# FFN's transposed halves in two PSUM banks, its second product and the heads' weighted values issued in halves

### Which function is being tuned?

```python
x = _layernorm(x + _L0_attn_ref(x, ...))     # 16 heads with ALiBi
x = _layernorm(x + _L0_xattn_ref(x, ...))
x = _layernorm(x + _L0_ffn_ref(x, ...))      # quantised FFN
x = _layernorm(x + _L1_attn_ref(x, ...))     # Fourier
x = _layernorm(x + _L1_xattn_ref(x, ...))    # 16 heads, quantised projections
x = _layernorm(x + _L1_ffn_ref(x, ...))      # 8 experts, top 2, and a shared one

def _L0_ffn_ref(x, W1, B1, W2, B2):
    X1_q, sX1 = quantize_rowwise(X1)
    X2 = gelu(int8_matmul_dequant_bias(X1_q, W1_q.T, sX1, sW1, B1))
    X2_q, sX2 = quantize_rowwise(X2)                     # 1024 columns
    return int8_matmul_dequant_bias(X2_q, W2_q.T, sX2, sW2, B2)

# in both attentions with heads
probs = softmax(scores)
out = einsum('bhij,bjhd->bihd', probs, v)
```

### What does the change do?

The FFN's two transposed halves go to two banks, 2 and 3, so that `turned_1` no longer waits until ScalarE has taken `turned_0` out. Y moves from bank 3 to the first 256 columns of bank 2, the bank of the first half; so `turned_0` of a tile now waits for the residual sum of the tile before, which reads Y. The second product is issued as two steps of four matmuls, each waiting for its own half of `ht` only. `weighed` of the attentions with heads is issued as two steps of eight matmuls in the same way. The other new steps (`k`, `queries`, `gate_up_end`, `scaled`) cut existing steps in two, with the second part due right after the first.

```diff
-        (ALIBI, "weighed"): (25.6, 35.8, 45.7, 54.1),
+        (ALIBI, "weighed"): (25.6, 25.64, 35.8, 35.84, 45.7, 45.74, 54.1, 54.14),
-        (FFN, "projected"): (72.8, 82.2, 86.1, 93.7),
+        (FFN, "projected"): (72.8, 72.84, 82.2, 82.24, 86.1, 86.14, 93.7, 93.74),
-        (CROSS, "weighed"): (112.1, 122.1, 134.1, 158.6),
+        (CROSS, "weighed"): (112.1, 112.14, 122.1, 122.14, 134.1, 134.14, 158.6, 158.64),
...
         if part == "weighed":
-
-            e.wait_ge(s.p_out, 2 * (base + u + 1))
-            e.wait_ge(s.v_out, base + u + 1)
...
+            u, half = divmod(t, 2)
+            p = u % 2
+            e.wait_ge(s.p_out, 2 * (base + u) + half + 1)
+            if half == 0:
+                e.wait_ge(s.v_out, base + u + 1)
...
-            for n in range(8):
+            for n in range(4 * half, 4 * half + 4):
                 for bt in range(2):
                     m = e.matmul(O[64 * bt:64 * bt + 64, n], s.pt[:, n, 64 * bt:64 * bt + 64],
                                  k.vb[:, p, bt, :, n, :], start=True, stop=True)
-            m.then_inc(s.weighed, 1)
+            if half:
+                m.then_inc(s.weighed, 1)
...
-    HB, HT, XT, Y = ps[:, 0:2, :], ps[:, 2, :], ps[:, 0, 0:D], ps[:, 3, 0:D]
-    k.left[ph] = {0: (s.pre, NT), 1: (s.pre, NT), 2: (s.ht_out, 2 * NT), 3: (ln.sum, count(ph, NT - 1))}
+    HB, HT, XT, Y = ps[:, 0:2, :], (ps[:, 2, :], ps[:, 3, :]), ps[:, 0, 0:D], ps[:, 2, 0:D]
+    k.left[ph] = {0: (s.pre, NT), 1: (s.pre, NT), 2: (ln.sum, count(ph, NT - 1)), 3: (s.ht_out, 2 * NT)}
...
         def half_turned(half):
             e.wait_ge(s.h_rounded, u + 1)
-            if past(2 * u + half):
-                e.wait_ge(s.ht_out, 2 * u + half)
+            if half and past(u):
+                e.wait_ge(s.ht_out, 2 * u)
+            if half == 0 and past(u):
+
+                e.wait_ge(ln.sum, count(ph, u - 1))
             for n in range(NF // 2):
                 at = (half * NF // 2 + n) * P
-                m = e.transpose(HT[:, n * P:(n + 1) * P], wide[:, p, at:at + P], k.ident)
+                m = e.transpose(HT[half][:, n * P:(n + 1) * P], wide[:, p, at:at + P], k.ident)
             m.then_inc(s.h_turned, 1)
...
         if part == "projected":
...
-            e.wait_ge(s.ht_out, 2 * (u + 1))
-
-            if past(u):
-                e.wait_ge(ln.sum, count(ph, u - 1))
-            for n in range(NF):
+            u, half = divmod(u, 2)
+
+            e.wait_ge(s.ht_out, 2 * u + half + 1)
+            for n in range(half * NF // 2, (half + 1) * NF // 2):
                 m = e.matmul(Y, ht[:, n, :], k.w2q[:, n, :], start=(n == 0), stop=(n == NF - 1))
-            m.then_inc(s.y_done, 1)
+            if half:
+                m.then_inc(s.y_done, 1)
```

More of the change, by code:

```diff
@@ L161 @@
             145.9, 150.1, 154.8),
+        ("split", "scaled"): (11.35, 16.95, 22.75, 30.45, 32.65, 33.95, 37.65, 38.85, 41.45, 44.65, 52.65, 57.55, 58.95, 60.75, 67.85, 68.75, 69.65, 78.35, 79.65, 82.05, 92.25, 93.85, 101.35, 102.25, 113.75, 117.65, 123.95, 124.75, 144.25, 145.95, 150.15, 154.85),
+        (CROSS, "queries"): (100.15, 112.55, 121.95, 134.55),
     },
@@ L295 @@
         ("prepare", "ffn_spread"): (42.1,),
+        (ALIBI, "k"): (5.35, 11.85, 21.55, 32.25),
+        (EXPERTS, "gate_up_end"): (125.05, 125.95, 132.25, 133.15, 135.35, 137.65, 138.75, 140.05, 140.95, 142.95, 144.35, 145.45, 148.35, 150.55, 153.55, 154.45, 156.15, 160.35, 161.25, 162.55, 163.45, 164.75, 167.45, 168.35, 169.65, 172.25, 173.15, 174.45, 176.65, 177.75, 180.15, 181.05, 182.85, 183.75, 185.05, 185.95, 187.35, 189.55, 190.45, 193.05, 193.95, 196.55, 197.85, 198.75, 201.45, 202.75, 203.65, 205.05),
     },
@@ L653, in scalar @@
     def scalar(e, part, i):
-        e.wait_ge(w_in[i % STAGED], 16 * (i // STAGED + 1))
+        if part == "high":
+            e.wait_ge(w_in[i % STAGED], 16 * (i // STAGED + 1))
         staged = we[:, i % STAGED, :]
-        nc.scalar.activation(k.w_hi[:, i * EC:(i + 1) * EC], staged, ACT.Copy, scale=W_SCALE).then_inc(s_scaled, 1)
-        nc.scalar.activation(staged, staged, ACT.Copy, scale=W_SCALE).then_inc(s_scaled, 1)
+        if part == "high":
+            nc.scalar.activation(k.w_hi[:, i * EC:(i + 1) * EC], staged, ACT.Copy,
+                                 scale=W_SCALE).then_inc(s_scaled, 1)
+        if part == "scaled":
+            nc.scalar.activation(staged, staged, ACT.Copy, scale=W_SCALE).then_inc(s_scaled, 1)
     def gpsimd(e, part, i):
@@ L794, in tensor @@
                 e.wait_ge(k.loaded["a0_q"], 16)
[L795 to L799, removed]
+            if not cross:
                 for c in range(KC):
                     for i in range(KC):
-                        m = e.matmul(dst[:, c * P:(c + 1) * P], wt[:, i, c * P:(c + 1) * P], s.xt[:, u, i, :],
-                                     start=(i == 0), stop=(i == KC - 1))
+                        e.matmul(QT[:, c * P:(c + 1) * P], k.a0["wq"][:, i, c * P:(c + 1) * P], s.xt[:, u, i, :],
+                                 start=(i == 0), stop=(i == KC - 1))
+        if part == ("qk" if cross else "k"):
+            if t == 0 and not cross:
+                e.wait_ge(k.loaded["a0_k"], 16)
+            for c in range(KC):
+                for i in range(KC):
+                    m = e.matmul(K[:, c * P:(c + 1) * P], wk[:, i, c * P:(c + 1) * P], s.xt[:, u, i, :],
+                                 start=(i == 0), stop=(i == KC - 1))
             m.then_inc(s.kproj, 1)
@@ L846, in tensor @@
         if part == "weighed":
-            e.wait_ge(s.p_out, 2 * (base + u + 1))
-            e.wait_ge(s.v_out, base + u + 1)
-            if past(u):
-                if cross:
[L852 to L856, removed]
-            for n in range(8):
+            u, half = divmod(t, 2)
[3 more added lines that the diff above has]
+                e.wait_ge(s.v_out, base + u + 1)
+                if past(u):
+                    if cross:
+                        e.wait_ge(cs.y_scaled, u)
+                    else:
+                        e.wait_ge(k.ln[0].sum, count(ph, u - 1))
+                if cross:
+                    e.wait_ge(cs.dequant, min(u + 2, NT))
+            for n in range(4 * half, 4 * half + 4):
                 for bt in range(2):
@@ L896, in scalar @@
                 m.then_inc(s.k_out, 1)
+        if part == ("queries" if cross else "keys"):
             for c in range(KC):
@@ L1330, in tensor @@
         if part == "turned_1":
+            if u == 0:
+                wait_banks(k, e, ph, 3)
             half_turned(1)
         if part == "projected":
-            if u == 0:
-                wait_banks(k, e, ph, 3)
-            e.wait_ge(s.ht_out, 2 * (u + 1))
-            if past(u):
-                e.wait_ge(ln.sum, count(ph, u - 1))
-            for n in range(NF):
+            u, half = divmod(u, 2)
+            e.wait_ge(s.ht_out, 2 * u + half + 1)
+            for n in range(half * NF // 2, (half + 1) * NF // 2):
                 m = e.matmul(Y, ht[:, n, :], k.w2q[:, n, :], start=(n == 0), stop=(n == NF - 1))
-            m.then_inc(s.y_done, 1)
+            if half:
+                m.then_inc(s.y_done, 1)
     def scalar(e, part, u):
@@ L1348, in half_out @@
             nc.scalar.activation(ht[:, half * NF // 2:(half + 1) * NF // 2, :],
-                                 HT.rearrange("p (n i) -> p n i", n=NF // 2), ACT.Copy,
+                                 HT[half].rearrange("p (n i) -> p n i", n=NF // 2), ACT.Copy,
                                  bias=-ROUND).then_inc(s.ht_out, 1)
@@ L1558, in experts @@
     PARTS = ((0, 0), (0, 1), (1, 0))
+    GATE_UP_STEPS = {name: [(a, c, n) for a, c in PARTS for n in range(KC)][at] for name, at in (
+        ("gate_up", slice(0, 3)), ("gate_up_end", slice(3, 6)))}
     LINKS = 12
@@ L1618, in tensor @@
                 e.wait_ge(s.hidden, i - 1)
[L1619 to L1623, removed]
+        if part in ("gate_up", "gate_up_end"):
+            u, unit = divmod(i, NU)
+            for a, c, n in GATE_UP_STEPS[part]:
+                m = e.matmul(GU[i % 2][:, 0:2 * FE], xt[:, u % 2, a, n, :], gu[c][:, n, unit, :],
+                             start=(a + c + n == 0), stop=(a == 1 and n == KC - 1))
+            if part == "gate_up_end":
+                m.then_inc(s.gate_up, 1)
         if part == "turned":
@@ L1836, in _ @@
                 phases[phase]["tensor"](e, part, t)
-                if (phase, part, t) == (ALIBI, "qk", 0):
+                if (phase, part, t) == (ALIBI, "k", 0):
                     warm(WARMING_AGAIN)
```

### What does the profiler show before the change?

The page is one execution under the profiler, slowest core; times in us unless marked ns, Lnnn a source line. Parts: engine busy times, 40 slices in busy tenths (PEclk is TensorE's granted clock), DMA queues, the critical chain, the costliest instruction groups (busy, mean ns, idle before and its releaser), DMA issues.

```text
span 223.1 us, 5190 instructions; the slowest of 8 cores (219.9 to 223.1 us)
## 1 busy us (share of the span) xinstructions
PE 202.9 (91%) x1863; PEld 157.8 (71%) x1863; DVE 151.8 (68%) x480; ACT 132.7 (59%) x303; POOL 104.9 (47%) x156
## 2 busy tenths in 40 slices
PE   8869999999999877878998798999999999999990
PEld 8747879889787554556577676678877777777780
DVE  0345399883788979989999798597448746733722
ACT  2133539998889988474865799539834332333410
POOL 2017316777377757886643945576622313020203
PEclk9995899999999999999999999999999999999998
DMA  6999993249612031212201000220000000000001
GB/s 136 274 328 286 287 275 100 88 104 334 215 37 75 10 97 37 55 56 79 64 1 40 0 3 0 76 62 18 0 3 0 3 0 0 3 25 0 3 24 50
DMA packets 10170, 18.10 MB, mean 81 GB/s; under 512 B 1824, under 2 KB 9120, under 8 KB 9632
## 3 DMA queue, kind: packets, MB, share of 16 engines
q1 hardware_dynamic: 10000, 17.75, 26.8%
q10 hardware_dynamic: 144, 0.01, 0.1%
HBM read 17.23 MB, written 0.52 MB: 80 GB/s over the span
## 4 chain that ended last, share of the span: by engine, by line
PE 40%; issue 4%; ACT 3%; POOL 2%; DVE 2%; POOLq 0%; ACTq 0%
PE ps L1621 19%; PE ps L1648 8%; PE ps L1633 3%; PE ps L760 2%; PE ps L859 1%; PE ps L843 1%; PE ps L815 1%; PE ps L802 1%; PE ps L1594 1%; POOL ln_odd_rstd L347 1%; PE ps L792 0%; ACT h_q_t L898 0%; POOL w_lo L662 0%; DVE w_c L991 0%; ACT w_staged L657 0%
## 5 line engine op out<-in xcount | busy, mean ns | idle before, releaser
L1621 PE MATMUL ps<-w_hi,shared 128*128 128x352 f16 x192 | 41.9, 313 | 0.0
L662 POOL TENSOR_TENSOR w_lo<-w_staged,w_hi 128x400 f16<-128x400 f32 x32 | 29.9, 944 | 14.8 <-ACT w_staged L657 14.8
L1657 ACT ACTIVATE ex_silu<-ps 128x176 f32<-128x176 f32 x48 | 15.2, 318 | 32.6 <-PE ps L1621 31.6
L1684 DVE SCALAR_TENSOR_TENSOR shared<-ex_silu,ex_coefs,ps 128x176 f32<-128x176 f32 x48 | 18.8, 395 | 15.3 <-ACT ex_silu L1657 14.7
L1027 POOL TENSOR_TENSOR h_scores<-h_scores,h_row_max 128x512 f32<-128x512 f32 x16 | 17.1, 1072 | 22.9 <-DVE h_row_max L942 22.6
L1648 PE MATMUL ps<-w_hi,shared 128*128 128x256 f16 (+1 forms) x136 | 25.2, 273 | 0.0
L1621 PEld LDWEIGHTS ps<-w_hi,shared 128*128 128x128 f16 x192 | 17.9, 98 | 7.8 <-issue 0.6
L1621 PE MATMUL ps<-w_lo,shared 128*128 128x352 f16 x96 | 22.2, 312 | 0.0
L1696 DVE TENSOR_TENSOR shared<-ps,shared 128x512 f16<-128x512 f32 (+1 forms) x20 | 12.1, 606 | 9.5 <-ACT shared L1672 9.3
L1648 PE MATMUL ps<-w_lo,shared 128*128 128x256 f16 (+1 forms) x68 | 18.5, 272 | 0.0
L656 ACT ACTIVATE w_hi<-w_staged 128x400 f16<-128x400 f32 x32 | 17.2, 536 | 0.0
(11 more groups left out here) (225 smaller groups left out, 511.7 us busy)
## 6 DMA issues: line engine op xcount, KB each, us to landing
w_staged<-in_experts SPq DMA_DIRECT2D x32, 200.0 KB, 2.7
shared<-in_ffn SPq DMA_DIRECT2D x1, 2048.0 KB, 11.6
shared<-in_four SPq DMA_DIRECT2D x1, 1920.0 KB, 13.3
w_late<-in_late SPq DMA_DIRECT2D x1, 1487.0 KB, 8.9
w_c<-in_c SPq DMA_DIRECT2D x1, 1024.0 KB, 7.5
h_x_t<-in_x_t SPq DMA_DIRECT2D x4, 128.0 KB, 10.0
early<-in_a_vo SPq DMA_DIRECT2D x1, 512.0 KB, 6.7
x_res<-in_x SPq DMA_DIRECT2D x1, 512.0 KB, 12.8
```

Of the source, the lines that this page charges most:

```text
L662: e.tensor_tensor(k.w_lo[:, cols], we[:, i % STAGED, :], k.w_hi[:, cols], ALU.subtract).then_inc(k.w_lo_done, 1)
L1621: m = e.matmul(GU[i % 2][:, 0:2 * FE], xt[:, u % 2, a, n, :], gu[c][:, n, unit, :], start=(a + c + n == 0), stop=(a == 1 and n == KC - 1))
L1657: nc.scalar.activation(act[:, i % 2], GU[i % 2][:, 0:FE], ACT.Silu, scale=LOGIT).then_inc(s.silu, 1)
L1684: e.scalar_tensor_tensor(out=h[:, u % 2, unit * FE:(unit + 1) * FE], in0=act[:, i % 2], scalar=co[:, u % 2, min(unit, E8):min(unit, E8) + ...
```

### How fast was the old version?

| | before |
|---|---|
| median of 3 runs | 226.98 us (225.72 to 253.91) |
| profiled execution, its own time | 225.11 us |
| profiled execution, span of its slowest core | 223.1 us |
| spans of the 8 cores | 219.9 to 223.1 us |
| TensorE busy | 202.9 us (91%) |
| VectorE busy | 151.8 us (68%) |
| ScalarE busy | 132.7 us (59%) |
| GpSimd busy | 104.9 us (47%) |

### What was expected?

The prediction took TensorE to bound the kernel from about 115 us, with VectorE and GpSimd setting the pace before. Gains of 0.6 us in the FFN and 0.55 us in the weighted values, 1.15 us in all, gave 225.8 us, range 223.0 to 227.8.

### What happened to the run time?

Run time went up by 0.58%.

The changed kernel took 226.19 us (median of 20 runs, 225.66 to 227.95) against 225.14 us of the kernel before (median of 20 runs). The ratio is 1.0058, with a 95% interval of 1.0033 to 1.0082: it is slower by about 1.3 us (0.7 to 1.9 us), well inside 2%, but clear of noise. A few executions, as the one of 253.91 us, have the cores of one half of the chip at a lower clock, and all ratios leave them out, so a ratio can differ a little from that of two medians.

What follows compares the result with a forecast made beforehand.

Steps and rivals of the forecast that it cites:

- TensorE bounds the kernel from about 115 us on: Whole kernel: from about 115 us the chain of waits runs almost wholly through TensorE's matmuls, so removing a wait shortens it.
- At most 3.0 us come free in the FFN, a fifth of which arrives: FFN, 74 to 100 us: 2.0 us of product waits and 1.0 us of transposes go; net 2.8 us gives 0.6 us.
- The new wait adds 0.2 us: FFN: a tile's first transposes now wait for the residual sum, 88.27 against 88.48 us, which adds 0.2 us.
- 0.55 us in the heads' weighted values: Heads' weighted values: half of 1.13 us of matmuls fits into the wait behind ScalarE's 0.59 us copy, saving 0.55 us.
- The other side, 229.0 us: FFN: transposes held by VectorE's crowded list delay everything behind them on TensorE, some 0.7 us on each of three tiles.

### Why was the prediction wrong?

The prediction was a small gain, 225.8 us from 226.98, as a sum of 1.15 us. What came was a loss: 226.19 us against 225.14 us, ratio 1.0058 (1.0033 to 1.0082). That 225.8 lies near 226.19 is luck: the sum started from a median of 3 executions, 226.98 us, one of which took 253.91 us, and 20 executions gave 225.14 us, from which the same gain would have led to 224.0 us. The main cause is a collision of VectorE and GpSimd that the change sets off by one wait. Y, the result of the FFN's second product, moved into the bank of the first transposed half, so the first transposes of FFN tile 2 wait for tile 1's residual sum. Behind them on TensorE stands the hidden product of tile 3, which feeds VectorE's bias pass; that pass starts 0.14 us later, and VectorE's next step, a 32-column operation on two SBUF operands, then starts 0.10 us after GpSimd's weight slice instead of 0.04 us before it. It takes 0.90 us instead of 0.18, and what is behind it comes about 0.85 us later, up to the end. With that wait alone added to the kernel before, the ratio was 1.0062; with GpSimd's slice held back until the step was done, in the otherwise unchanged new kernel, it was 0.9984, and the step took 0.18 us.

- **TensorE bounds the kernel from about 115 us on**: right only from about 127 us. From there to 212 us the chain of waits of core 7 of the kernel before lies on TensorE for 81.6 of 85 us. Between 115 and 127 us it lies on TensorE for 6.7 us and on ScalarE for 4.7 us, and in the new kernel on GpSimd and VectorE for 8.6 us and on TensorE for 1.2 us, so a second path was nearly as long. The loss came on the path of VectorE and GpSimd and nothing took it up: 0.85 us at the Fourier layer's normed values, 0.84 us at the first router logits, 0.9 us at the end of the lowest core.
- **At most 3.0 us come free in the FFN, a fifth of which arrives**: the waits did shrink, 3.1 to 1.5 us for the second product and 1.0 us to nothing for the transposes, 2.6 us in all. What came of them was small: in the new kernel with the step moved ahead of the collision, the FFN's last product ended 0.46 us earlier than in the kernel before (25.44 against 25.90 us after the first FFN transpose), but the first logits only 0.06 us earlier (56.38 against 56.44). With the collision removed by TensorE's order instead (the transposes behind the hidden product), the logits came at 56.41 to 56.47 us, no earlier than before. The term was a fifth of 2.8 us, 0.6 us at the end; it measures 0.06 us at most. The fifth had no row behind it. VectorE and GpSimd set the pace between, as the prediction said, and that left less: VectorE's sums behind the products show no idle time ahead of them in the timeline of the kernel before.
- **The new wait adds 0.2 us**: this is the step that failed most. The transposes of the new kernel started 0.32 us later on core 7 (14.61 against 14.29 us after the first FFN transpose) and the bias pass behind the hidden product 0.14 us, so its size as a wait was of the right order. What it set off was not asked: which operation of another engine stood close beside the one that moved. The timeline of the kernel before had it, the step at 89.19 us and the slice at 89.23. The term was 0.2 us, to be cut to a fifth; it measures 0.85 us, and turns the sum round.
- **0.55 us in the heads' weighted values, since TensorE's wait for ScalarE's copy lies on the chain**: missed. With the weighted values alone in halves the ratio was 0.9988 (0.9939 to 1.0036), and the next transposes started at 54.70 instead of 54.71 us after the first FFN transpose. The wait was on the chain of waits, but the operation behind it had a second supplier, GpSimd's apply, that ended at 126.54 us on core 7 of the kernel before, where the transposes started at 126.70: next to no slack. The 0.7 us wait for ScalarE turned into 0.4 us for GpSimd, and the matmuls took 1.41 us from first to last instead of 1.13.
- **The other side, 229.0 us, with the transposes held by VectorE's crowded list, 0.7 us on each of three tiles**: the right place and the right wait, but the wrong mechanism and size. TensorE stands idle for it in one tile only, for 0.15 us on core 7; the cost is not the holding.
- **The rest of the 1.3 us** is not explained, and may be nothing: the interval of the ratio, 0.7 to 1.9 us, holds the 0.85 us. Averaged over the cores and over the executions behind the ratios, the span was 1.10 us longer than before with the wait alone added, and 0.80 us longer in the new kernel with the weighted values put back. One hint is TensorE's clock. A core whose granted clock falls to 1.2 GHz for about 3 us between 115 and 133 us ends about 1.5 us late. 16 of 24 cores did so in the three kernels with the loss (the new one, the one with the wait alone, the one with the weighted values put back), against 6 of 40 in the five without. The cores of one execution are not independent, and one execution of each was profiled, so whether and why the clock falls more often there stays open.

### What carries over to other kernels?

Before a wait of a tenth of a us is moved in a kernel whose engines run fixed lists, look in the timeline for VectorE operations on two SBUF operands that stand close beside a GpSimd operation on SBUF: which of the two starts first decides 0.7 us here, and no wait of VectorE shows it, only the operation's own length (0.90 us instead of 0.18). Here a short wait on the engine that has time to spare (0.39 us on GpSimd), or one place in a list, put it right. A wait on the chain of waits is worth at most what the next operation's second-latest supplier leaves, so read that supplier's end as well. Moving an accumulator into another bank moves a dependency with it, and what stands behind that dependency in the list pays.

### What did the runs show of the hardware?

- A VectorE step of 32 columns with two SBUF operands took 0.83 to 0.91 us on all 8 cores of the three kernels where it started 0.09 to 0.16 us behind a GpSimd TENSOR_TENSOR of 128x400 elements, and ended 0.05 us after that one; it took 0.18 to 0.19 us in the five others. Being 0.03 us ahead was enough to be free of it, and GpSimd's three slices took 2.75 to 2.77 us either way.
- A second, smaller collision of the kind stood in the kernel before already, on every core. VectorE's step of 32 columns at 86.42 us on core 7, with two SBUF operands, took 0.40 us and ended 0.06 us after GpSimd's sum; the same line takes 0.19 us where GpSimd isn't ahead of it:

```profile
86.03 0.73 POOL L1241 TENSOR_TENSOR x_res<-x_res,w_late 128x256 f32<-128x256 f32 x1 [0.58 <-DVE shared L1267]
86.42 0.40 DVE L1490 TENSOR_TENSOR fa_newton<-fa_newton,fa_norms 128x32 f32<-128x32 f32 x1
```

- Not every GpSimd operation does it: with the step one place ahead, it ran from 86.76 to 86.95 us inside GpSimd's 128x1 TENSOR_TENSOR of 86.71 to 87.29 us, and took 0.19 us.
- A pass of VectorE with one operand in PSUM (0.69 us, 128x512) ran beside the slices in the kernel before and after, and took the same 0.69 us in the Fourier layer's last tile (113.95 us, core 7 before), where no slice ran.
- Halves of the weighted values need more time from the first matmul to the last, 1.41 us against 1.13, since the second half waits for its copy in between; the step in halves started 52.91 us after the first FFN transpose instead of 53.65, and stood open longer.
